# Other PSUM banks for the last chunk's output rows, and another order of VectorE's work at the end of a graph network kernel

**Trace summary.** How to read it: one execution, slowest core, us unless ns; L and a number is a source line. 1 busy time by engine, 2 the same in 40 slices (tenths; PEclk the granted TensorE clock), 3 DMA queues, 4 the chain that set the end, 5 groups by cost and what they waited for, 6 DMA issues and landing times.

```text
span 1002.2 us, 11848 instructions
## 1 busy us (share of the span) xinstructions
PE 976.3 (97%) x4522; PEld 445.9 (44%) x4522; DVE 705.4 (70%) x1115; ACT 444.2 (44%) x630; POOL 36.7 (4%) x43
## 2 busy tenths in 40 slices
PE   6999999999999999999999999999999999999995
PEld 3444444444444444444444444444444444444443
DVE  4999977888885677756657765676675667545756
ACT  3656664553353245423434542353344335322443
POOL 0310100000000000000000000000000010001100
PEclk9999999999999999999999999999999999999998
DMA  9999993234720454283035508601580581032101
GB/s 330 385 417 355 395 328 98 61 77 105 210 63 1 129 154 85 39 220 110 1 85 149 134 11 183 167 8 42 148 173 6 138 224 55 1 110 80 43 1 42
DMA packets 199112, 134.34 MB, mean 134 GB/s; under 512 B 61712, under 2 KB 191376, under 8 KB 194960
## 3 DMA queue, kind: packets, MB, share of 16 engines
q1 hardware_dynamic: 196752, 125.20, 43.3%
q0 software_dynamic: 2304, 8.39, 2.1%
HBM read 102.11 MB, written 16.78 MB: 119 GB/s over the span
## 4 chain that ended last, share of the span: by engine, by line
PE 93%; DVE 2%; issue 1%; ACT 1%; DMA 1%; SPq 1%; ACTq 0%; DVEq 0%
PE bank L1612 38%; PE bank L1733 19%; PE bank L1720 12%; PE bank L1554 11%; PE bank L1748 11%; PE bank L1814 1%; DMA tmp<-in_adj 1%; PE bank L1795 1%; SPq L365 0%; DVE pq_words L1027 0%; DVE tmp L922 0%; DVE areg L1181 0%; ACT split L555 0%; ACT pq_words L577 0%; ACT areg L528 0%
## 5 line engine op out<-in xcount | busy, mean ns | idle before, releaser
L1612 PE MATMUL bank<-areg,xop_words 128*128 128x512 fp8e4 x1792 | 389.4, 379 | 4.0 <-issue 2.3
L1612 PEld LDWEIGHTS bank<-areg,xop_words 128*128 128x128 f16 x1792 | 174.8, 98 | 216.2 <-issue 3.7
L674 ACT ACTIVATE areg<-pq_words 128x512 f16<-128x512 f32 x90 | 56.3, 629 | 192.3 <-DVE pq_words L1254 83.3
L1554 PE MATMUL bank<-areg,xop_words 128*128 128x512 fp8e4 x512 | 112.7, 383 | 4.0 <-ACT areg L528 4.0
L1733 PE MATMUL bank<-areg,pq_words 128*128 128x512 f16 x504 | 113.3, 379 | 0.0
L1733 PE MATMUL bank<-areg,w 128*128 128x512 f16 x378 | 91.9, 379 | 0.0
L1290 DVE SCALAR_TENSOR_TENSOR areg<-pq_words,areg 128x512 f16<-128x512 f32 x90 | 62.6, 696 | 32.3 <-ACT areg L674 30.6
L1554 PEld LDWEIGHTS bank<-areg,xop_words 128*128 128x128 f16 x512 | 50.4, 99 | 65.8 <-issue 7.1
L1748 PE MATMUL bank<-split,w 128*128 128x512 f16 x336 | 79.4, 379 | 0.0
L528 ACT ACTIVATE areg<-tmp 128x2048 fp8e4<-128x2048 int32 x32 | 61.1, 1910 | 37.9 <-DMA tmp<-in_adj 19.1
L1733 PEld LDWEIGHTS bank<-areg,pq_words 128*128 128x128 f16 x504 | 49.3, 98 | 59.5 <-DVE areg L1290 0.2
(11 more groups left out here) (188 smaller groups left out, 1105.3 us busy)
## 6 DMA issues: line engine op xcount, KB each, us to landing
areg<-kept_operands SPq DMA_DIRECT2D x112, 512.0 KB, 4.3
tmp<-in_adj SPq DMA_DIRECT2D x16, 1024.0 KB, 7.5
tmp<-in_adj_t SPq DMA_DIRECT2D x16, 1024.0 KB, 8.0
kept_operands<-xop_words POOLq DMA_DIRECT2D x11, 512.0 KB, 8.1
areg<-in_x SPq DMA_DIRECT2D x8, 512.0 KB, 7.2
kept_operands<-areg SPq DMA_DIRECT2D x4, 1024.0 KB, 10.2
kept_operands<-tmp POOLq DMA_DIRECT2D x5, 512.0 KB, 3.3
pq_words<-in_gate_w SPq DMA_DIRECT2D x6, 384.0 KB, 6.2
```

The source lines that it names most:

```text
L674: nc.scalar.activation(y_dst(t, g, name)[:, 0, :], src, ACT.Copy, scale=PSC).then_inc(s_yh, 1)
L1554: return nc.tensor.matmul(dst[:, :], state_n[:, j, part, feat(f)], adj8[:, j, cols(c)], start=j == 0 and part == 0, stop=j == JT - 1 and p ...
L1612: last = nc.tensor.matmul(dst[:, :], xop[:, m // 2, operand_block(xo, part, m % 2), :], place8[:, mo, m, :], start=first and m == pairs[0] ...
```

**Timings so far.**

| what | before |
|---|---|
| time, median of 3 runs | 1004.8 us (1004.45 to 1006.57) |
| the profiled execution | 1003.96 us, its span 1002.2 us |
| PE busy | 976.3 us (97%) |
| DVE busy | 705.4 us (70%) |
| ACT busy | 444.2 us (44%) |
| DMA, mean over the span | 134 GB/s |
| share of PE in the chain of waits that ended last | 93% |

**Computes.**

```python
state = x
for _ in range(5):
    a_in  = A   @ (state @ in_W.T  + in_b)
    a_out = A.T @ (state @ out_W.T + out_b)
    a = concatenate([a_in, a_out, state], axis=-1)
    r = sigmoid(a @ r_W.T + r_b)
    z = sigmoid(a @ z_W.T + z_b)
    h = tanh(concatenate([a_in, a_out, r * state], axis=-1) @ h_W.T + h_b)
    state = (1 - z) * state + z * h
out = tanh(state @ o1_W.T + o1_b) @ o2_W.T + o2_b
y = x + out
y = (y - mean(y, -1)) / sqrt(var(y, -1) + 1e-5)
```

**Change tried.** Chunk 3's output rows go to banks 0, 1, 6 and 7 in place of 0 to 3, and `head_out(3)` waits for ScalarE's last gate in place of VectorE's additions. The additions of chunk 2 are moved ahead: two of them in front of, two behind the second half of the last state split (`last_split_lo(1)`). Its statistics lie around the last `head_split`, two on each side. Of chunk 3's additions, two come before the refinement of chunk 2's inverse root and two behind it; chunk 3's statistics come after all four. No arithmetic is added or removed.

```diff
         def head_rows(c, j):
             if c == CH - 1:
-                return bank[j][:, 0:D]
+                return bank[(0, 1, 6, 7)[j]][:, 0:D]
             return bank[2 + j // 2 if c == 2 else 6 - j // 2][:, (j % 2) * D:(j % 2 + 1) * D]
...
                 update(n, c, 1)
                 if t == LAST and c == CH - 1:
+                    add_rows(2, range(JC // 2))
                     last_split_lo(1)
+                    add_rows(2, range(JC // 2, JC))
...
+            def add_rows(c, js):
+                dve.wait_ge(s_xb, c + 1)
+                for j in js:
+                    dve.wait_ge(s_o2, 2 * c + 1 + (j if c == CH - 1 else j // 2))
+                    rows = y[:, c % 2, j, :]
+                    nc.vector.scalar_tensor_tensor(rows, head_rows(c, j), UO2, rows, ALU.mult, ALU.add) \
+                        .then_inc(s_y, 1)
+
...
+            def variance(part):
+                js = slice(part * JC, (part + 1) * JC)
+                nc.vector.tensor_scalar(ln_t[:, 0, js], ln_mv[:, js, 1], LN_EPS, None, ALU.add).then_inc(s_var, 1)
+
             def inverse_root_by_act(part):
                 js = slice(part * JC, (part + 1) * JC)
                 var, a, b, r, mr, root = [ln_t[:, i, js] for i in range(6)]
-                nc.vector.tensor_scalar(var, ln_mv[:, js, 1], LN_EPS, None, ALU.add).then_inc(s_var, 1)
                 dve.wait_ge(s_var, part + 1)
                 dve.wait_ge(s_root, part + 1)
...
-            residual_rows(2, range(JC // 2))
+            statistics(2, 0)
+            statistics(2, 1)
             head_split(CH - 1)
-            residual_rows(2, range(JC // 2, JC))
+            statistics(2, 2)
+            ln_link(statistics(2, 3))
             aggregate(range(JC))
+            variance(0)
+            add_rows(CH - 1, range(JC // 2))
             inverse_root_by_act(0)
-            residual(CH - 1)
+            add_rows(CH - 1, range(JC // 2, JC))
+            for j in range(JC):
+                last = statistics(CH - 1, j)
+            ln_link(last)
             aggregate(range(JC, 2 * JC))
+            variance(1)
             inverse_root_by_act(1)
             normalize(CH - 1, JC, range(JC // 2))
...
             def head_out(c):
-                if 0 < c:
+                if c == CH - 1:
+                    pe.wait_ge(s_act, GT * CH * STEPS)
+                elif 0 < c:
                     pe.wait_ge(s_y, JC * c)
```

**Effect.** The kernel needs nearly the same time, 0.16% less.

| what | before | changed |
|---|---|---|
| time, median of 22 runs each | 1004.22 us | 1002.24 us |
| ratio, 95% interval | | 0.9984 (0.9976 to 0.9992) |
| the profiled execution | 1003.96 us, span 1002.2 us | 1002.82 us, span 1001.0 us |
| mark to chunk 3's aggregation | 18.47 us | 16.90 us |
| mark to the end of the span | 24.45 us | 22.82 us |

The changed kernel is faster. Its median is 1.98 us (0.20%) lower; the ratio over all runs, 0.9984, is worth 1.6 us, and its interval allows 0.8 to 2.4 us.

A forecast was written before the change was run, and what follows sets the result against it. The prediction took TensorE to bound the first 980 us and VectorE's queue to set the end of the last 18; 0.78 + 0.31 - 0.07 - 0.1 = 0.9 us earlier gave 1004.0 us, range 1003.1 to 1005.2 us.

The forecast's parts named there:

- two of chunk 2's additions leave the stretch behind the hidden split: VectorE, second half of hidden split to chunk 3's aggregation: two additions fewer there, 0.78 us earlier.
- chunk 3's first additions hide the wait for ScalarE's root: VectorE at chunk 2's root: additions fill the 0.34 us wait for ScalarE, 0.31 us net gain.
- chunk 3's rows are there when VectorE comes for them: VectorE, chunk 3's four additions and four statistics: 3.17 us before, about 3.24 us as packed work, booked as -0.07 us.
- the early additions delay the state split: VectorE ahead of the last state split: two additions take 0.87 us where 0.79 us was idle, all behind 0.1 us later.
- The frame: Last 18 us: a serial VectorE-TensorE-VectorE chain sets the end; the 980 us before and the lengths behind the aggregation stay.
- TensorE's earlier start and higher clock: TensorE's 24 output matmuls: other banks let them end 3.3 us earlier, mostly off the path, since VectorE's queue sets the end.
- The starting point: Time of the kernel before from which the forecast subtracted its gain: 1004.8 us, the median of three runs.
- That the time would move by less than 0.2%: Whole kernel: time within 0.2% of before, chance 0.93; faster by over 0.2% 0.04, slower by over 0.2% 0.03.
- The path to the other side: Output matmuls start at half clock, early additions wait for rows and delay chunk 2's root; end near 1005.1 us.

**Why the prediction was wrong.**

Times in this section count from one mark, the start of the last gate's 12 matmuls over the adjacency operands, some 24 us ahead of the end.

**The main cause of the outcome.** The gain comes from VectorE's new order, in the last 19 us: it starts chunk 3's aggregation at 16.90 us in place of 18.47. With the old banks and the new order it also came at 16.90 us, and the time was 0.9974 of before (0.9964 to 0.9984), like that of the whole change on the same chip, 0.9975 (0.9964 to 0.9985; over the 22 runs of each it was 0.9984). With the new banks and the old order it came at 18.17 us, and the time was 1.0001 of before (0.9990 to 1.0012). The new order has two effects. It takes work and a wait off VectorE's path, and since chunk 2's additions then lie ahead of the hidden split, it also lets TensorE start 1.8 us earlier without any new bank.

The 1.57 us split up so. Each of the first three parts comes from a trace that differs in that part alone from the changed kernel or from the one before, and the last two are read off all traces:

| part | forecast | measured | shown by |
|---|---|---|---|
| two of chunk 2's additions leave the stretch behind the hidden split | 0.78 | 0.76 | put back: 17.66 us in place of 16.90 |
| chunk 3's first additions hide the wait for ScalarE's root | 0.31 | 0.41 | put behind the root: 17.31 in place of 16.90 |
| chunk 3's rows are there when VectorE comes for them | -0.07 | 0.30 | new banks alone: 18.17 in place of 18.47 |
| the early additions delay the state split | -0.1 | 0 | the split stands at 7.10 us with and without them |
| hidden split earlier | none | 0.07 | 9.59 us in place of 9.65 |
| sum | 0.92 | 1.54 of 1.57 | |

**The frame held in the main.** The forecast put the gain in the last 18 us, on VectorE's queue of work, and took the length of what follows the aggregation as unchanged (5.98 us before, 5.92 after). It said that TensorE's earlier start and higher clock would mostly not be on the path: of the 3.4 us by which the output matmuls end earlier (17.09 us before, 13.67 after), the new banks alone turned 0.30 us into time. It credited the early start to the new banks, though; the new order with the old banks had it too (10.89 us behind the mark).

**The step that failed most: "Four additions and four statistics of chunk 3 took 3.17 us with little idle time; as packed work they take about 3.24 us".** It put VectorE's waits for chunk 3's rows at next to nothing and booked a loss of 0.07 us; the runs showed a gain of 0.30. Before, the chain of waits ran through 18 of the output matmuls (3.12 us) up to chunk 3's second addition; TensorE started 12.71 us behind the mark and soon fell to half the granted clock, so the rows came later than VectorE wanted them. With TensorE early and nothing else changed, the first addition came 0.13 us sooner behind the start of the root's refinement, and the eight operations took 3.01 us in place of 3.17. The packed estimate added up lengths of merged rows. An addition lasts 0.48 us on average, but the next one starts 0.4 us after it, and an operation that needs nothing of the one before starts about 0.08 us ahead of its end: in the changed kernel chunk 3's first addition started at 991.18 us of the span, while the variance ahead of it ran from 991.09 to 991.26.

**The delay of 0.1 us did not come.** The forecast said that the two additions put ahead of the last state split would delay it by 0.1 us, and set the 0.87 us of two additions against 0.79 us of idle time. The same overlap at both ends lets them fit exactly. The hidden split even came 0.07 us sooner; that small step is seen in all traces in which VectorE no longer waits for its own statistics just ahead of its wait for ScalarE (9.58 or 9.59 us, against 9.65 and 9.66 where it does). No run undid this wait by itself, so that it is the cause is read from the traces and not shown by a test.

**The root.** The wait for it was seen and its hiding put at 0.31 us; 0.41 us was measured, because overlap is won on both sides of the inserted additions too: the pair started 0.09 us behind the variance and took 0.80 us to the start of the refinement, which without it had stood 0.51 us behind the variance. So the pair cost 0.38 us there, where behind the root it takes 0.79.

**The starting point.** The forecast subtracted 0.9 us from 1004.8 us, the median of three runs, and said 1004.0 us where its own sum gives 1003.9; 22 runs gave 1004.22 for the kernel before. That 0.6 us and the 0.65 us by which the gain was put too small carried the time, 1002.24 us, below the range that began at 1003.1. Either error alone would not have done it: 1004.8 less 1.6 us is 1003.2, and 1004.22 less 0.9 us is 1003.3, both just inside. The traces hold 1.6 us, which is what the ratio 0.9984 says too; that the medians lie 1.98 us apart is within the uncertainty of the comparison, and what the rest consists of stays open. That the time would move by less than 0.2% came out as most likely said, but narrowly, and the interval of the ratio reaches down to 0.9976.

**The path to the other side was real, though it was not taken.** The forecast named it: early additions that wait for rows and hold up the root. With TensorE held to nearly its old start (12.57 us), and at half the clock for its first 2.6 us, VectorE waited 2.67 us for the first row, the aggregation came at 19.65 us, 1.18 us later than before, and the whole gain was lost; the one timed run took 1004.32 us. By an estimate from that trace some 0.9 us of this was the price of having the additions ahead of the root, since the refinement with its 0.88 us would have fitted into the wait. So the new order of chunk 3's additions pays because TensorE is early.

**What to carry to other kernels.**

In a tail where two engines take turns, follow the chain of waits line by line before an engine is called off the path; and when an order is repacked, take start-to-start distances from the trace, not the lengths of the instructions. Work pulled ahead of a wait can make another buffer needless: here the early additions freed the old banks in time, and the new banks added nothing. An operation put ahead of a longer chain on an engine that works in the order of the program must have its data by then, else the whole chain waits with it.

**What the runs showed of the hardware.**

- The granted clock of TensorE fell to one half (1.2 of 2.4 GHz) in the two traces whose output matmuls came after 3.33 us of idle time (the kernel before) and 3.18 us (the run that held TensorE back); after 1.50 us of idle time it stayed at 1.00 until they were done. The same 24 matmuls took 4.38, 4.06 and 2.78 us. The Trainium skill ("TensorE: Matmul & The Clock Gate", § HAM oscillation — how this bites in real kernels) says that pauses that are too long throttle the array again; these traces agree.
- The fall did not come at the same place in the two. Before, it came about 1 us after the matmuls had begun again. In the run that held TensorE back it came some 0.8 us ahead of the first of them, when the engine had been idle for 2.4 us (worked out from the mean clock of 0.85 between 988 and 989 us), and about 2.6 us after they had begun the clock was at 1.00 again (mean 0.95 between 992 and 993 us). A forecast of the clock should therefore give a range.
- On VectorE a small operation that needs the one before it starts about 0.2 us after that one's start (0.16 us long, the root's refinement), while four independent aggregations of 0.15 us took 0.38 us together, under 0.08 us from start to start. The Trainium skill ("VectorE: DVE Perf Modes", § The DRAIN you can't avoid) says that the next operation does not start until the pipe is empty, and adds that one that is not held starts earlier; the second half is what this case shows.
